# Hybrid state-space, attention and expert kernel on eight cores: which states are split, where the z projections stand, how many buffers silu(z) has

## The chip, the cores and the metric

The kernel runs on all 8 cores of one Trainium2 chip. The metric is the device time of the slowest core, in microseconds (us). There is one kernel launch; all tensors are fp32 unless said otherwise.

## The reference, cut to what matters

The input has 4 images of 128 channels on 64 x 64 points, so 4 sequences of 4096 tokens. Two stages of a selective state-space block (E = 256 channels, N = 16 states, 4 taps of a causal convolution) are followed by distance attention and a top-2 expert layer. The change lies in the state-space block:

```python
xm, z = split(un @ W_in[i])
xm = silu(causal_conv(xm, conv_w[i]) + conv_b[i])
dbl = xm @ W_xp[i]                       # R rows for dt, N for B, N for C
dt = softplus(dbl[..., :R] @ W_dt[i] + b_dt[i])
dA = exp(dt[..., None] * A)              # per channel and state
dBx = dt[..., None] * Bm[:, :, None, :] * xm[..., None]
h = dA_t * h + dBx_t                     # a scan over the 4096 tokens, per channel and state
y = einsum('ben,bn->be', h, C_t)
y = (y + Dp[i] * xm) * silu(z)
out = u + y @ W_out[i]
```

## The kernel before, in words

Tokens lie along the free axis in chunks of 512, channels on the 128 partitions; the 256 channels are two halves (`h` = 0, 1). Stage 0 computes 32 chunks (on every core all of them), stage 1 computes 8. Inside a chunk everything runs over the 16 states `n`. The order of work is written out by hand: each engine has its own loop `ssm` over the chunk's states, and tables of numbers (`PE_AT`, `ACT_AT`, `DVE_AT`, `POOL_AT`) say at which state the work that belongs to a neighbouring chunk is put in. Engines meet only through semaphores.

For state `n` of chunk `t`:

- VectorE (DVE), `inputs`: multiplies dt*x, which ScalarE (ACT) has copied to the PSUM pair `dtx_banks`, with the row of B (in `bc_ring`) into the PSUM pair `u_banks`, both halves in one instruction (L691). Then `scans` runs the recurrence for each half (L710), decay from `work`, input from `u_banks`, result back into `work`.
- A state in `SPLIT` shares this out: DVE makes the input of half 0 alone (L687), GpSimd (POOL) makes that of half 1 in SBUF, `up` (`split_input`, L788, up to three ahead in `UP_SLOTS`), and ACT writes the decay of half 1 into the second bank of `u_banks` (`decay_in_bank`, L593), which it may do once both scans of the state before are done. The scan of half 1 is then L706.
- ACT, `decays` (L587): exp(dt*A) into `work` for the state three ahead.
- POOL, `read_out` (L798): both halves of the scan's result times the row of C, into one of three `hc` buffers.
- TensorE (PE), `gather` (L423): adds `hc` to the PSUM pair `psum_y` by a product with the identity, two states after its own place in the loop (`LATE = 2`). So states 14 and 15 of a chunk are gathered at places 0 and 1 of the next chunk's loop.

Once a chunk, at places set by the tables: `conv` (L377; for chunk t + 2, in four halves at places 13, 14, 15 and 0 of the next), `gate` (L364, the z projection of chunk t + 1), `silu` (x and z silus of chunk t + 1, L529 and L536, between two table loads, at place 1 on ACT), `skip` (L416, the product with D that opens the sum in `psum_y`; it waits until the gating of the chunk before has read `psum_y`), `dbl`, `step`, `softplus`, `step_x` (dt*x, L223, on POOL), `scale_rows` (L213, on POOL), `place_dtx` (L567). `gated` (L718) on DVE multiplies the finished sum of chunk t - 1 with silu(z) after state 1 of chunk t; `finish` (L406) multiplies by W_out; `residual` (L723) adds.

B and C rows come back from DRAM by DMA from the sync engine's queue in groups of two states into four slots of `bc_ring` (`load_bc`); a load waits until the read-outs of the group in its slot are done.

In fp32 each matrix product appears in the profile as two records, so a `gather` of both halves is four.

Of the kernel before, what the change touches and what calls it, by code (L numbers as in the profile page):

```python
# [6 lines left out]
ALU = mybir.AluOpType  # L7
ACT = mybir.ActivationFunctionType
# [4 lines left out]
P = 128  # L13
CH = 512
# [7 lines left out]

BC_GROUP, BC_SLOTS, BC_COPIES = 2, 4, 16
LEAD = 3
SPLIT = (4, 5, 6, 9, 10, 11, 12, 13, 14, 15)
UP_SLOTS, UP_LEAD = 3, 2

OPEN = 1


SP_AT = dict(store_bc=6)
PE_AT = dict(skip=2, gate=(2, 3), dbl=4, step=(5, 5), finish=8, centre=8, var=9, conv=((13, 14), (15, 16)))
ACT_AT = dict(silu=1, rows=4, softplus=6, centred=8, rstd=10, normed=12, affine=14, kept=3)
DVE_AT = dict(gated=1, residual=9, statistics=10)
POOL_AT = dict(scale_rows=10, step_x=9)
LATE = 2


# [2 lines left out]
def hybrid_kernel(nc, x, bn_gamma, bn_beta, ln_gamma, ln_beta, W_in, conv_w, conv_b, W_xp, W_dt, b_dt, A_log, Dp,  # L41
# [9 lines left out]
    N = A_log.shape[2]  # L51
    NX = router_w.shape[1]
    HALVES = E // P
# [18 lines left out]
    with ExitStack() as ctx:  # L72
# [37 lines left out]
        S = {n: sem(n) for n in names}  # L110
# [13 lines left out]
        def sbs(name, shape, dt=F32):  # L124
            return stage_memory.enter_context(nc.sbuf_tensor(name, shape, dt))
# [5 lines left out]
        dt_s = sbs("dt_s", [P, 2, HALVES, CH])  # L131
        xm = sbs("xm", [P, 2, HALVES, CH])
        dtx = sbs("dtx", [P, 2, HALVES, CH])
        zs = sbs("zs", [P, 2, HALVES, CH])
        yg = sbs("yg", [P, HALVES, CH])
        up = sbs("up", [P, UP_SLOTS, CH])
        un = sbs("un", [P, 2, HIST + CH])
# [35 lines left out]
        psum_y, psum_u, psum_dtx, prep = bank[0:2], bank[2:4], bank[4:6], bank[6:8]  # L173
# [15 lines left out]
        def gate_bank(t, h):  # L189
            return psum_u[h] if t in FIRST else prep[h]  # L190
# [10 lines left out]
        def split_index(t, n):  # L201

            return t * len(SPLIT) + SPLIT.index(n)

        def decays_before(t, n):

            return t * (PAIRS - len(SPLIT)) + HALVES * n - sum(k < n for k in SPLIT)

        def scale_rows(engine, t):

            engine.wait_ge(S["rstd_ready"], OPEN + t + 1)
            engine.wait_ge(S["squares_ready"], OPEN + t + 1)
            engine.tensor_tensor(D[:, :], D[:, :], RS[:, :], ALU.mult).then_inc(S["scaled_rows"], 1)  # L213
# [49 lines left out]
        with nc.Block() as block:  # L263
# [78 lines left out]
            def _(pe):  # L342
                mm = pe.matmul
                AT = PE_AT

# [12 lines left out]
                def gate(t, h):  # L358

                    if t in FIRST:  # L360
                        pe.wait_ge(S["normed_ready"], OPEN + t + 1)
                    else:
                        pe.wait_ge(S[f"xm_ready{h}"], OPEN + t + 1)
                    mm(gate_bank(t, h)[:, :], w_z[:, h * P:(h + 1) * P], un[:, t % 2, HIST:HIST + CH],  # L364
                       start=True, stop=True).then_inc(S[f"z_ready{h}"], 1)

                def conv(t, h, taps):

                    if 0 in taps:
                        pe.wait_ge(S["normed_ready"], OPEN + t + 1)  # L370
                        if t in SECOND:
                            pe.wait_ge(S[f"xm_ready{h}"], OPEN + t)
                        elif h:
                            pe.wait_ge(S["dt_ready1"], OPEN + t)
                            pe.wait_ge(S["resid_done"], OPEN + max(t - 2, 0))
                    for k in taps:
                        last = mm(prep[h][:, :], w_cv[:, k, h * P:(h + 1) * P], un[:, t % 2, k:k + CH],  # L377
                                  start=k == 0, stop=k == TAPS - 1)
                    if TAPS - 1 in taps:
                        last.then_inc(S[f"conv_ready{h}"], 1)  # L380
# [46 lines left out]
                def ssm(s, q):  # L427
                    t = T0[s] + q
                    mid, norm = q + 1 < COUNT[s], q + 2 < COUNT[s]
                    for k in range(N):  # L430
                        if q and mid and k + N == AT["conv"][1][1]:
                            conv(t + 1, 1, HALF_TAPS[1])
                        if k == AT["skip"]:
                            skip(t)
                        if mid and k in AT["gate"]:
                            gate(t + 1, AT["gate"].index(k))
                        if mid and k == AT["dbl"]:
                            dbl(t + 1)
                        for h in range(HALVES):
                            if mid and k == AT["step"][h]:  # L440
                                step(t + 1, h)
                        if norm and k == AT["centre"]:
                            centre(t + 2)
                        if q and k == AT["finish"]:
                            finish(t - 1, t + 1 + mid)
                        if norm and k == AT["var"]:
                            var(t + 2)
                        for h in range(HALVES):
                            if norm and k in AT["conv"][h]:
                                conv(t + 2, h, HALF_TAPS[AT["conv"][h].index(k)])  # L450
                        if k >= LATE:
                            gather(t, k - LATE)
                        elif q:
                            gather(t - 1, N + k - LATE)

                for s in range(STAGES):
                    t0 = T0[s]
# [23 lines left out]
            def _(act):  # L481
                go = act.activation
                AT = ACT_AT
# [47 lines left out]
                def z_silu(t, h):  # L531

                    act.wait_ge(S[f"z_ready{h}"], OPEN + t + 1)
                    if t >= 2:
                        act.wait_ge(S["y_done"], OPEN + (t - 1) * HALVES)
                    go(zs[:, t % 2, h, :], gate_bank(t, h)[:, :], ACT.Silu).then_inc(S[f"zs_ready{h}"], 1)  # L536

                def silu(t):

# [36 lines left out]
                def decays(t, n):  # L576
# [5 lines left out]
                    for h in range(HALVES):  # L582
                        if n == 0:
                            act.wait_ge(S[f"dt_ready{h}"], OPEN + t + 1)
                        if h and n in SPLIT:
                            continue
# [51 lines left out]
                for s in range(STAGES):  # L638
                    t0 = T0[s]
# [33 lines left out]
            def _(dve):  # L673
                AT = DVE_AT
# [38 lines left out]
                def gated(t):  # L713

                    dve.wait_ge(S["sum_done"], OPEN + (t + 1) * N)
                    dve.wait_ge(S["out_ready"], OPEN + t)
                    for h in range(HALVES):
                        dve.tensor_tensor(yg[:, h, :], zs[:, t % 2, h, :], psum_y[h][:, :], ALU.mult).then_inc(S["y_done"], 1)  # L718

                def residual(t):  # L720

# [21 lines left out]
                for s in range(STAGES):  # L743
                    t0, end = T0[s], T0[s] + COUNT[s]
# [30 lines left out]
            @block.gpsimd  # L775
            def _(pool):
                TT = pool.tensor_tensor
                AT = POOL_AT

                def split_input(t, n):  # L780

                    i, g = split_index(t, n), t * N + n
                    pool.wait_ge(*bc_loaded(g // BC_GROUP))
                    pool.wait_ge(S["dtx_ready"], OPEN + t + 1)
                    if i >= UP_SLOTS:
                        back = (i - UP_SLOTS) // len(SPLIT), SPLIT[(i - UP_SLOTS) % len(SPLIT)]
                        pool.wait_ge(S["scan_done"], OPEN + (back[0] * N + back[1] + 1) * HALVES)
                    TT(up[:, i % UP_SLOTS, :], dtx[:, t % 2, 1, :], bc_row(g, 0), ALU.mult).then_inc(S["up_done"], 1)  # L788

                def read_out(t, n):  # L790

                    g = t * N + n
                    if n % BC_GROUP == 0:
                        pool.wait_ge(*bc_loaded(g // BC_GROUP))
                    if g >= HRING:
                        pool.wait_ge(S["sum_done"], OPEN + g - HRING + 1)
                    pool.wait_ge(S["scan_done"], OPEN + (g + 1) * HALVES)
                    TT(hc[:, g % HRING, :, :], work[:, g % WRING, :, :],  # L798
                       bc_row(g, 1).rearrange("p (o c) -> p o c", o=1).to_broadcast([P, HALVES, CH]), ALU.mult).then_inc(S["hc_done"], 1)

                def ssm(s, q):
                    t = T0[s] + q
                    mid, norm = q + 1 < COUNT[s], q + 2 < COUNT[s]
                    for n in range(N):
                        if norm and n == AT["scale_rows"]:
                            scale_rows(pool, t + 2)
                        if n + UP_LEAD in SPLIT:
                            split_input(t, n + UP_LEAD)
                        if mid and n == AT["step_x"]:
                            step_x(pool, t + 1)  # L810
                        read_out(t, n)

                for s in range(STAGES):
                    t0 = T0[s]
                    scale_rows(pool, t0 + 1)
                    for q in range(COUNT[s]):
                        ssm(s, q)

# [600 lines left out]
```

## Time and profile before

| | us |
|---|---|
| three runs, median (lowest to highest) | 2895.77 (2833.98 to 3050.02) |
| the profiled execution | 2833.38 |
| its span, slowest core | 2831.5 |
| spans of the eight cores | 2822.0 to 2831.5 |

The rows further down are of the core with the longest span. "Busy" is time in which an instruction of the engine ran; an idle time is printed with what ended it. A row of a timeline has the start and the length in us, and in brackets how long the engine had been idle before it and who released it. A wait for several semaphores is put down to the one that came last. Lines are those of the kernel before; in the changed kernel, lines behind the gates of PE (L437) stand one lower, and behind POOL's loop six.

### The profile page before, as it was taken

The page shows a single profiled execution, that of the slowest core. Times are in us where ns is not written, and L with a number is a line of the kernel's source. Part 1 is how long each engine was busy: PE and PEld are TensorE (multiplying, and loading weights), DVE is VectorE, ACT ScalarE, POOL GpSimd, SP SyncE. Part 2 cuts the span into 40 slices and gives each one's busy share as a digit, 9 for nine tenths or more (in the row PEclk, how much of TensorE's full clock was granted, in tenths as well). Part 3 has the DMA queues.
Part 4 walks back from the last instruction along what each step waited for, and adds up shares of the span by engine and source line. Part 5 has one row for each costly group of instructions (what it writes and reads, how often), then busy time and mean ns, then how long its engine had stood idle before and what let it go on. Part 6 is the DMA issues. An engine that isn't in the chain of part 4 may idle for free. (4 is left out here: it accounts for less than half of the span.)

```text
span 2831.5 us, 22034 instructions; the slowest of 8 cores (2822.0 to 2831.5 us)
## 1 busy us (share of the span) xinstructions
PE 2397.1 (85%) x5089; PEld 954.5 (34%) x5089; DVE 2475.0 (87%) x2542; ACT 1636.7 (58%) x2699; POOL 2131.8 (75%) x1136
## 2 busy tenths in 40 slices
PE   2888888888888888888888888875898887799999
PEld 1333333333333333333333333322333332344432
DVE  3899999999999999999999999994999999757764
ACT  2656565666656665666656666544566664466651
POOL 0788999899989999899989999893899999700000
PEclk9999999998999989998999989998889899999999
DMA  5767677676676767677676767672867666200000
GB/s 148 180 161 162 165 162 166 157 172 159 159 168 156 171 160 166 156 171 163 156 172 152 175 156 166 156 170 52 217 154 174 156 162 165 52 1 0 0 0 15
DMA packets 84210, 393.29 MB, mean 139 GB/s; under 512 B 18520, under 2 KB 21232, under 8 KB 42480
## 3 DMA queue, kind: packets, MB, share of 16 engines
q1 hardware_dynamic: 84080, 391.89, 59.4%
q8 instruction: 41, 0.67, 0.1%
q14 instruction: 89, 0.73, 0.1%
HBM read 348.87 MB, written 42.99 MB: 138 GB/s over the span
## 5 line engine op out<-in xcount | busy, mean ns | idle before, releaser
L798 POOL TENSOR_TENSOR hc<-work,bc_ring 128x1024 f32<-128x1024 f32 x640 | 1500.6, 2355 | 220.1 <-DVE work L710 155.3
L423 PE MATMUL y_banks<-hc,ident 128*128 128x512 f32 x2560 | 1363.6, 668 | 266.7 <-POOL hc L798 266.0
L710 DVE TENSOR_TENSOR_SCAN work<-work,kept,u_banks 128x512 f32<-128x512 f32 x770 | 962.8, 1273 | 19.9
L423 PEld LDWEIGHTS y_banks<-hc,ident 128*128 128x128 f32 x2560 | 510.3, 207 | 1051.3 <-issue 623.3
L587 ACT ACTIVATE work<-dt_s,A_s 128x512 f32<-128x512 f32 x880 | 593.3, 709 | 1.1 <-POOL hc L798 0.2
L593 ACT ACTIVATE u_banks<-dt_s,A_s 128x512 f32<-128x512 f32 x400 | 276.2, 690 | 464.7 <-DVE work L706 341.2
L788 POOL TENSOR_TENSOR up<-dtx,bc_ring 128x512 f32<-128x512 f32 x400 | 508.9, 1272 | 0.9 <-DMA bc_ring<-bc_rows_dram 0.9
L706 DVE TENSOR_TENSOR_SCAN work<-u_banks,kept,up 128x512 f32<-128x512 f32 x350 | 441.9, 1263 | 10.0 <-ACT u_banks L593 7.6
L377 PE MATMUL prep_banks<-un,w_cv 128*128 128x512 f32 x640 | 310.6, 612 | 25.1 <-ACT un L520 25.1
L691 DVE TENSOR_TENSOR u_banks<-dtx_banks,bc_ring 128x1024 f32<-128x1024 f32 x240 | 295.5, 1231 | 36.2 <-DMA bc_ring<-bc_rows_dram 22.6
L687 DVE TENSOR_TENSOR u_banks<-dtx_banks,bc_ring 128x512 f32<-128x512 f32 x400 | 270.4, 676 | 0.0
L536 ACT ACTIVATE zs<-prep_banks 128x512 f32<-128x512 f32 x76 | 45.4, 597 | 329.7 <-PE prep_banks L364 329.7
L377 PEld LDWEIGHTS prep_banks<-un,w_cv 128*128 128x128 f32 x640 | 130.7, 205 | 201.9 <-issue 184.3
L1185 ACT ACTIVATE e<-t0s,nk 128x512 f32<-128x512 f32 x128 | 91.9, 721 | 94.5 <-DVE t0s L1245 93.1
L710 DVE TENSOR_TENSOR_SCAN work<-work,cols,u_banks 128x512 f32<-128x512 f32 x110 | 137.6, 1273 | 2.8
L213 POOL TENSOR_TENSOR ln<-ln 128x512 f32<-128x512 f32 x38 | 48.2, 1268 | 106.5 <-ACT ln L514 106.5
L416 PE MATMUL y_banks<-xm,D_diag 128*128 128x512 f32 x160 | 79.1, 617 | 53.9 <-DVE yg L718 53.9
L529 ACT ACTIVATE xm<-prep_banks,evec 128x512 f32<-128x512 f32 x80 | 55.0, 687 | 109.5 <-PE prep_banks L377 109.1
L718 DVE TENSOR_TENSOR yg<-zs,y_banks 128x512 f32<-128x512 f32 x80 | 51.3, 683 | 75.0 <-PE y_banks L423 75.0
L1118 PE MATMUL y_banks<-QTs,KTs 128*128 128x512 f32 x176 | 91.9, 608 | 10.1 <-DVE t0s L1245 9.2
L1245 DVE TENSOR_TENSOR t0s<-y_banks,nq 128x512 f32<-128x512 f32 x88 | 60.3, 689 | 35.5 <-PE y_banks L1118 34.9
L223 POOL TENSOR_TENSOR dtx<-dt_s,xm 128x1024 f32<-128x1024 f32 x38 | 89.5, 2355 | 0.0
(203 smaller groups left out, 2063.0 us busy)
## 6 DMA issues: line engine op xcount, KB each, us to landing
bc_ring<-bc_rows_dram SPq DMA_DIRECT2D x320, 1024.0 KB, 7.6
bc_rows_dram<-xp_rows SPq DMA_DIRECT2D x40, 1024.0 KB, 10.7
X<-in_x_dram SPq DMA_DIRECT2D x5, 2048.0 KB, 17.9
work<-in_L_conv_conv_w_dram SPq DMA_DIRECT2D x2, 512.0 KB
out_dram<-X SPq DMA_DIRECT2D x4, 256.0 KB, 2.1
ew<-in_L_ffn_expert_w_dram SPq DMA_DIRECT2D x1, 512.0 KB
work<-in_L_conv_W_in_dram SPq DMA_DIRECT2D x2, 128.0 KB
w_z<-in_L_conv_W_in_dram SPq DMA_DIRECT2D x2, 128.0 KB
```

Of the source, the lines that this page charges most:

```text
L377: last = mm(prep[h][:, :], w_cv[:, k, h * P:(h + 1) * P], un[:, t % 2, k:k + CH], start=k == 0, stop=k == TAPS - 1)
L423: last = mm(psum_y[h][:, :], ident[:, :], hc[:, (t * N + n) % HRING, h, :], start=False, stop=n == N - 1)
L587: go(work[:, g % WRING, h, :], dt_s[:, t % 2, h, :], ACT.Exp, scale=A_s[:, stage_of(t) * HALVES + h, n:n + 1]).then_inc(S["decay_ready"], 1)
L593: go(psum_u[1][:, :], dt_s[:, t % 2, 1, :], ACT.Exp, scale=A_s[:, stage_of(t) * HALVES + 1, n:n + 1]).then_inc(S["decay_banked"], 1)
L687: dve.tensor_tensor(psum_u[0][:, :], psum_dtx[0][:, :], bc_row(g, 0), ALU.mult).then_inc(S["inputs_done"], 1)
L691: dve.tensor_tensor(u_banks[:, :, :], dtx_banks[:, :, :], row, ALU.mult).then_inc(S["inputs_done"], 1)
L706: dve.tensor_tensor_scan(slot, psum_u[1][:, :], up[:, i % UP_SLOTS, :], first, ALU.mult, ALU.add).then_inc(S["scan_done"], 1)
L710: dve.tensor_tensor_scan(slot, slot, psum_u[h][:, :], first, ALU.mult, ALU.add).then_inc(S["scan_done"], 1)
L788: TT(up[:, i % UP_SLOTS, :], dtx[:, t % 2, 1, :], bc_row(g, 0), ALU.mult).then_inc(S["up_done"], 1)
L798: TT(hc[:, g % HRING, :, :], work[:, g % WRING, :, :], bc_row(g, 1).rearrange("p (o c) -> p o c", o=1).to_broadcast([P, HALVES, CH]), ALU. ...
L1118: mm(bank[k % 3][:, :], KTs[:, k * P:(k + 1) * P], part(QTs, c), start=True, stop=True).then_inc(S["scores_ready"], 1)
L1185: go(e1[:, k % 2, :], t0s[:, k % 2, :], ACT.Exp, bias=nk2[:, k:k + 1], scale=2.0).then_inc(S["inner_exp_done"], 1)
```

## The change

The split states stay ten, but other ones: 1, 3, 4, 6, 8, 9, 11, 12, 14, 15 instead of 4, 5, 6 and 9 to 15. Since POOL makes an `up` two states ahead, the one of state 1 is made at the end of the chunk before, or ahead of the loop for a stage's first chunk. On POOL `step_x` moves from place 9 to 10 and `scale_rows` from 10 to 11. On PE both `gate` products stand at place 2, ahead of `skip`. `zs` has three buffers, so that silu(z) waits for the gating one chunk further back.

```diff
-SPLIT = (4, 5, 6, 9, 10, 11, 12, 13, 14, 15)
+SPLIT = (1, 3, 4, 6, 8, 9, 11, 12, 14, 15)
...
-PE_AT = dict(skip=2, gate=(2, 3), dbl=4, step=(5, 5), finish=8, centre=8, var=9, conv=((13, 14), (15, 16)))
+PE_AT = dict(gate=(2, 2), skip=2, dbl=4, step=(5, 5), finish=8, centre=8, var=9, conv=((13, 14), (15, 16)))
...
-POOL_AT = dict(scale_rows=10, step_x=9)
+POOL_AT = dict(scale_rows=11, step_x=10)
...
-        zs = sbs("zs", [P, 2, HALVES, CH])
+        zs = sbs("zs", [P, 3, HALVES, CH])
...
+                        for h in range(HALVES):
+                            if mid and k == AT["gate"][h]:
+                                gate(t + 1, h)
                         if k == AT["skip"]:
                             skip(t)
-                        if mid and k in AT["gate"]:
-                            gate(t + 1, AT["gate"].index(k))
...
-                    if t >= 2:
-                        act.wait_ge(S["y_done"], OPEN + (t - 1) * HALVES)
-                    go(zs[:, t % 2, h, :], gate_bank(t, h)[:, :], ACT.Silu).then_inc(S[f"zs_ready{h}"], 1)
+                    if t >= 3:
+                        act.wait_ge(S["y_done"], OPEN + (t - 2) * HALVES)
+                    go(zs[:, t % 3, h, :], gate_bank(t, h)[:, :], ACT.Silu).then_inc(S[f"zs_ready{h}"], 1)
...
                         if n + UP_LEAD in SPLIT:
                             split_input(t, n + UP_LEAD)
+                        elif mid and n + UP_LEAD - N in SPLIT:
+                            split_input(t + 1, n + UP_LEAD - N)
...
                     scale_rows(pool, t0 + 1)
+                    for n in range(UP_LEAD):
+                        if n in SPLIT:
+                            split_input(t0, n)
```

TensorE around the border of two chunks, before; the first rows are the last convolutions and gathers, L416 is the skip product, L364 the gates (`w_z`), L389 the `dbl` product:

```order
L377 MATMUL prep_banks<-un,w_cv 128x512 x2
L423 MATMUL y_banks<-hc,ident 128x512 x4
L416 MATMUL y_banks<-xm,D_diag 128x512 x2
L364 MATMUL prep_banks<-un,w_z 128x512
L423 MATMUL y_banks<-hc,ident 128x512 x2
L364 MATMUL prep_banks<-un,w_z 128x512
L423 MATMUL y_banks<-hc,ident 128x512 x2
L389 MATMUL prep_banks<-xm,w_xp 40x512 x2
```

The same place now:

```order
L377 MATMUL prep_banks<-un,w_cv 128x512 x2
L423 MATMUL y_banks<-hc,ident 128x512 x4
L364 MATMUL prep_banks<-un,w_z 128x512 x2
L416 MATMUL y_banks<-xm,D_diag 128x512 x2
L423 MATMUL y_banks<-hc,ident 128x512 x4
L389 MATMUL prep_banks<-xm,w_xp 40x512 x2
```

Both gates have moved ahead of the skip product, and the two gathers that stood between and behind them follow it together.

GpSimd from the `up` of state 11 to the start of the next chunk, before (`hc` is a read-out, `up` a split input, `dtx` is step_x, `ln` scale_rows):

```order
L788 TENSOR_TENSOR up<-dtx,bc_ring 128x512
L223 TENSOR_TENSOR dtx<-dt_s,xm 128x1024
L798 TENSOR_TENSOR hc<-work,bc_ring 128x1024
L213 TENSOR_TENSOR ln<-ln 128x512
L788 TENSOR_TENSOR up<-dtx,bc_ring 128x512
L798 TENSOR_TENSOR hc<-work,bc_ring 128x1024
L788 TENSOR_TENSOR up<-dtx,bc_ring 128x512
L798 TENSOR_TENSOR hc<-work,bc_ring 128x1024
L788 TENSOR_TENSOR up<-dtx,bc_ring 128x512
L798 TENSOR_TENSOR hc<-work,bc_ring 128x1024
L788 TENSOR_TENSOR up<-dtx,bc_ring 128x512
L798 TENSOR_TENSOR hc<-work,bc_ring 128x1024 x5
```

Now, from the `up` of state 12 (the one of state 11 and read-out 9 stand ahead of it):

```order
L789 TENSOR_TENSOR up<-dtx,bc_ring 128x512
L223 TENSOR_TENSOR dtx<-dt_s,xm 128x1024
L799 TENSOR_TENSOR hc<-work,bc_ring 128x1024
L213 TENSOR_TENSOR ln<-ln 128x512
L799 TENSOR_TENSOR hc<-work,bc_ring 128x1024
L789 TENSOR_TENSOR up<-dtx,bc_ring 128x512
L799 TENSOR_TENSOR hc<-work,bc_ring 128x1024
L789 TENSOR_TENSOR up<-dtx,bc_ring 128x512
L799 TENSOR_TENSOR hc<-work,bc_ring 128x1024 x2
L789 TENSOR_TENSOR up<-dtx,bc_ring 128x512
L799 TENSOR_TENSOR hc<-work,bc_ring 128x1024 x2
```

The read-out between `dtx` and `ln` is that of state 10 now and was that of state 9. The last `up` is that of the next chunk's state 1, and it stands between the read-outs of states 14 and 15.

ScalarE at the start of a chunk, from the copy that places dt*x to the first decay behind the silus, before (L540 and L614 load tables, L529 and L536 are the x and z silus):

```order
L567 COPY dtx_banks<-dtx 128x1024
L587 ACTIVATE work<-dt_s,A_s 128x512 x3
L573 COPY kept<-work 128x4
L540 ACT_TABLE_LOAD
L529 ACTIVATE xm<-prep_banks,evec 128x512 x2
L536 ACTIVATE zs<-prep_banks 128x512 x2
L614 ACT_TABLE_LOAD
L587 ACTIVATE work<-dt_s,A_s 128x512 x2
L573 COPY kept<-work 128x4
L593 ACTIVATE u_banks<-dt_s,A_s 128x512
```

The same place now:

```order
L568 COPY dtx_banks<-dtx 128x1024
L588 ACTIVATE work<-dt_s,A_s 128x512
L594 ACTIVATE u_banks<-dt_s,A_s 128x512
L588 ACTIVATE work<-dt_s,A_s 128x512
L574 COPY kept<-work 128x4
L541 ACT_TABLE_LOAD
L530 ACTIVATE xm<-prep_banks,evec 128x512 x2
L537 ACTIVATE zs<-prep_banks 128x512 x2
L615 ACT_TABLE_LOAD
L588 ACTIVATE work<-dt_s,A_s 128x512 x2
L594 ACTIVATE u_banks<-dt_s,A_s 128x512
```

The decay of state 1 into the bank (L594) now stands ahead of the table load and the silus, and that of state 3 behind them.

## Rows read from the trace of the kernel before

**Rows 1.** The page, busy us of each engine, share of the span, instructions.

```profile
PE 2397.1 (85%) x5089; PEld 954.5 (34%) x5089; DVE 2475.0 (87%) x2542; ACT 1636.7 (58%) x2699; POOL 2131.8 (75%) x1136
```

**Rows 2.** Waits of DVE, 130 to 1960 us: us in total, times, longest.

```profile
DVE yg L718 <- PE y_banks L423: 58.7, 31, 4.6
DVE work L706 <- ACT u_banks L593: 6.7, 30, 0.2
```

**Rows 3.** Waits of DVE, 2030 to 2400 us, in the second stage.

```profile
DVE yg L718 <- PE y_banks L423: 11.6, 6, 2.3
DVE work L706 <- POOL up L788: 2.7, 8, 0.4
DVE work L706 <- ACT u_banks L593: 1.4, 6, 0.2
```

**Rows 4.** Timeline of DVE over one chunk: start, us, instruction, idle before.

```profile
1005.48 1.23 DVE L691 TENSOR_TENSOR u_banks<-dtx_banks,bc_ring 128x1024 f32<-128x1024 f32 x1
...
1014.69 1.28 DVE L718 TENSOR_TENSOR yg<-zs,y_banks 128x512 f32<-128x512 f32 x2 [1.74 <-PE y_banks L423]
1015.90 1.23 DVE L691 TENSOR_TENSOR u_banks<-dtx_banks,bc_ring 128x1024 f32<-128x1024 f32 x1
...
1025.44 1.28 DVE L706 TENSOR_TENSOR_SCAN work<-u_banks,cols,up 128x512 f32<-128x512 f32 x1 [0.17 <-ACT u_banks L593]
1026.64 0.67 DVE L687 TENSOR_TENSOR u_banks<-dtx_banks,bc_ring 128x512 f32<-128x512 f32 x1
...
1029.72 0.68 DVE L687 TENSOR_TENSOR u_banks<-dtx_banks,bc_ring 128x512 f32<-128x512 f32 x1
...
1032.92 1.23 DVE L691 TENSOR_TENSOR u_banks<-dtx_banks,bc_ring 128x1024 f32<-128x1024 f32 x1
...
1036.74 1.23 DVE L691 TENSOR_TENSOR u_banks<-dtx_banks,bc_ring 128x1024 f32<-128x1024 f32 x1
...
1040.38 0.68 DVE L687 TENSOR_TENSOR u_banks<-dtx_banks,bc_ring 128x512 f32<-128x512 f32 x1
...
1063.42 1.23 DVE L691 TENSOR_TENSOR u_banks<-dtx_banks,bc_ring 128x1024 f32<-128x1024 f32 x1
```

**Rows 5.** Timeline of POOL, second half of the same chunk.

```profile
1048.81 1.26 POOL L213 TENSOR_TENSOR ln<-ln 128x512 f32<-128x512 f32 x1
1050.03 1.26 POOL L788 TENSOR_TENSOR up<-dtx,bc_ring 128x512 f32<-128x512 f32 x1
1051.26 2.33 POOL L798 TENSOR_TENSOR hc<-work,bc_ring 128x1024 f32<-128x1024 f32 x1
...
1061.86 11.59 POOL L798 TENSOR_TENSOR hc<-work,bc_ring 128x1024 f32<-128x1024 f32 x5
```

**Rows 6.** The page, DMA issues: count, KB each, median us to landing.

```profile
bc_ring<-bc_rows_dram SPq DMA_DIRECT2D x320, 1024.0 KB, 7.6
```

**Rows 7.** Timeline of PE, second half of the same chunk.

```profile
1048.89 2.71 PE L423 MATMUL y_banks<-hc,ident 128*128 128x512 f32 x4 [3.86 <-POOL hc L798]
1053.64 3.56 PE L423 MATMUL y_banks<-hc,ident 128*128 128x512 f32 x4 [2.05 <-POOL hc L798]
1057.04 1.88 PE L377 MATMUL prep_banks<-un,w_cv 128*128 128x512 f32 x4
1058.76 1.88 PE L423 MATMUL y_banks<-hc,ident 128*128 128x512 f32 x4
```

**Rows 8.** Two us of PE: busy (records), granted clock, DMA share, GB/s.

```profile
1053.00:1055.00 2.00, 1.36 (x2) 0.50 0.93 205
```

**Rows 9.** Timeline of ACT, the silus and what follows them in that chunk.

```profile
1018.91 0.60 ACT L536 ACTIVATE zs<-prep_banks 128x512 f32<-128x512 f32 x1 [6.96 <-PE prep_banks L364]
...
1022.10 1.28 ACT L614 ACT_TABLE_LOAD   x1
1023.40 1.33 ACT L587 ACTIVATE work<-dt_s,A_s 128x512 f32<-128x512 f32 x2
...
1024.72 0.68 ACT L593 ACTIVATE u_banks<-dt_s,A_s 128x512 f32<-128x512 f32 x1
```

More of the change, by code:

```diff
@@ L717, in gated @@
                     for h in range(HALVES):
-                        dve.tensor_tensor(yg[:, h, :], zs[:, t % 2, h, :], psum_y[h][:, :], ALU.mult).then_inc(S["y_done"], 1)
+                        dve.tensor_tensor(yg[:, h, :], zs[:, t % 3, h, :], psum_y[h][:, :], ALU.mult).then_inc(S["y_done"], 1)
                 def residual(t):
```

## The prediction

> **What bounds the kernel now.** I read the page's busy line first. VectorE (DVE) is busy 87% of the span, TensorE (PE) 85%, GpSimd (POOL) 75% [rows 1]. No engine is plainly the bound, and the share mixes a long scan stage with a short attention tail in which POOL rests. So the second view is the list of DVE's waits inside the scan stages. In the first stage it lost 58.7 us before the gating (L718) in 31 places and 6.7 us before the scan of the split half (L706) in 30 places [rows 2]; in the second stage 11.6 us in 6 places, 2.7 us for `up` and 1.4 us for the decay [rows 3]. One of the 31 is the 4.6 us wait at the end of the stage. That leaves 54.1 us in 30 chunks and 11.6 us in 6: 65.7 us in 36 chunks, 1.83 us each. Nothing else stops DVE in the middle of the stages, so DVE is the bound there, and each chunk has one real hole.
>
> The third view is the timeline of one chunk on DVE. The chunk begins at 1005.48 and the next one at 1063.42: 57.94 us, of which 1.74 is the wait at the gating [rows 4] and about 0.2 the wait for a decay. Without both a chunk would take 56.0 us.
>
> Why is the sum of the chunk before late? POOL's timeline: from state 9 on it never rests, and the last three read-outs of the chunk come out of a block of five that starts at 1061.86 [rows 5]. A read-out advances POOL by 11.59/5 = 2.31 us, an `up` by 1.23 (1050.03 to 1051.26), scale_rows by 1.22. So POOL's backlog grows over states 9 to 15, all split, each with its `up`, and with step_x and scale_rows in the same stretch. PE's timeline shows what that does: it waits 3.86 us for the read-out of state 9 and 2.05 us for that of state 10 and starts the latter at 1053.64 (48.2 us into the chunk); its four records take 3.40 us, since the clock granted there is 0.50, the 1.2 GHz level [rows 7, 8]. Then come four half convolutions and five gathers, 36 records at 1.72 us for four (1057.04 to 1058.76): 15.5 us, until 1072.5. The gating starts at 1072.69. So at the gating the wait ends with PE, which works off what POOL held back 20 us earlier; POOL itself has finished state 15 at 1061.86 + 3 x 2.31 = 1068.8.
>
> **The change, part by part.** All times below count from a chunk's first DVE instruction.
>
> *DVE's own work.* Ten split states remain, so every duration stays. What can change is the cost of neighbours. Unsplit to unsplit 3.82 us (1032.92 to 1036.74), split to split 3.08, split to unsplit 3.20, unsplit to split 3.64 [rows 4]. Before a chunk has 4, 8, 2 and 2 of these, after 0, 4, 6 and 6. Four pairs of 3.82 + 3.08 = 6.90 become four of 3.20 + 3.64 = 6.84: 0.2 us less in a chunk at most, and nothing is taken for it. The chunk without waits stays at 56.0 us. The gating comes earlier, though: after one unsplit and one split state, at 3.64 + 3.20 = 6.84, where before it was wanted at 7.5.
>
> *POOL.* Adding the pitches, DVE finishes state 8 at 31.6. POOL has caught up by then (its sum per chunk, 16 x 2.31 + 10 x 1.23 + 2.32 + 1.22 = 52.8 us, leaves 3.2 us, which fall before states 2, 3, 5 and 8). From there it runs unbroken: read-out 8, `up` 11, read-out 9, `up` 12, step_x, read-out 10 take 3 x 2.31 + 2 x 1.23 + 2.32 = 11.7 us, so read-out 10 is ready at 43.4, not at 48.1. On to read-out 15, with `up` 1 of the next chunk now ahead of it: 1.22 + 3 x 1.23 + 5 x 2.31 = 16.5, at 59.9, which is 3.9 into the next chunk, not 5.4. The added `up` costs read-out 15 its 1.23 us and is paid. Its other wait is the next chunk's rows in `bc_ring`. Their load is released by read-out 9 (37.5) and lands after 7.6 us in the median [rows 6], so it is there at about 45, 11 us early; if it were not, read-out 15 and all of the gating would wait behind it.
>
> *PE.* From gather 10 on it has 40 records (six gathers, four half convolutions), 17.2 us at full clock. Starting at 43.5 they end at 60.7, 4.7 into the next chunk. The other bound is read-out 15: 3.9 + 1.72 and a hand-over of 0.17, 5.8. To the first the clock adds something the trace shows only for the old rhythm: gather 10 took 3.40 instead of 1.72, a loss of 1.7. By that row the sum is ready at 4.7 + 1.7 + 0.2 = 6.6, before 6.84: no wait. The bounds: full clock throughout, also no wait; gather 10 and the convolution behind it both at 1.2 GHz, a loss of 3.4, ready at 8.3, a wait of 1.5. I take the nearest row but charge 0.2 us a chunk, since the margin is 0.2 to 0.3 and the second stage, without its statistics instruction on DVE, has a chunk 0.6 shorter.
>
> PE pauses from about 39.3 to 43.5 before gather 10; in [rows 7] the burst after the pause of 3.86 took 2.71 us for its four records and that after the further pause of 2.05 took 3.56, against 1.88 where it worked on without one. The Trainium skill, "TensorE: Matmul & The Clock Gate", section "HAM oscillation", says that matmul bursts with waits between them make the engine fall back to its slow clock each time. By that rule, the trace agrees in kind: both bursts after a pause are slow. It speaks against this change, which makes the last pause longer, and what it would give is the first rival below.
>
> *Gate matmuls ahead of the skip product, three zs buffers.* Before, the z silus waited for gates behind the skip, which waited for the gating: ScalarE (ACT) stood 6.96 us before the first one [rows 9]. Now the gates wait for xm_ready alone, and zs for a buffer that has long been free. But the silu block stands on ACT behind the decay of state 1, now split and waiting for the end of state 0. The chain, with the steps of [rows 9]: 3.7 end of state 0; 0.65 decay into the bank, 0.65 next decay, 0.1 the kept copy, 1.3 table load, 1.35 for two x silus of a decay's size: 7.75. The second gate 0.86 and its tail of 0.16, the second z silu 0.6: 9.4. Table load 1.3, two decays 1.24, decay of state 3 into the bank 0.68: 12.6. DVE wants it at 3.64 + 3.20 + 1.21 (the gating, 1014.69 to 1015.90) + 3.64 = 11.7 and the first two instructions of state 3, 3.20 - 1.28 = 1.9: 13.6. Margin 1.0, so it costs nothing, and the 0.2 us waits for decays go. If PE runs the two gates at 1.2 GHz (+1.7), that cover is gone and 0.7 us comes on the path. The skip, now after the gates, ends near 10.6 and gather 0 at 12.3; POOL needs that only for read-out 3 at 14.9.
>
> The Trainium skill, "ScalarE: Activation LUTs", section "What ACT_TABLE_LOAD costs", gives 2.66 us for a switch with its drain. With two switches in the chain that would make it 2.7 us longer, 1.7 beyond the margin in each of 36 chunks, and the gain would shrink to some 10 us. Here the next activation starts 1.30 us after the load starts [rows 9], so the measurement decides.
>
> *Startup and ends of stages.* The DMA wait, the convolutions and the last gating (4.6 us) keep their chains: DVE's last scan, one read-out, one gather. Nothing gained.
>
> **The sum.** Gone: 65.7 at the gating, 6.7 + 1.4 = 8.1 for decays, 2.7 for `up` in the second stage (POOL is no longer late) and some 0.8 in the first stage's first chunks: 77 us. Left or new: 36 x 0.2 = 7. Net 70. The profiled execution took 2833.4 us (span 2831.5 and 1.9 around it), so 2764. It lies at the low end of the three runs shown (2834 to 3050, median 2896), whose spread is larger than the effect; I forecast for executions like the profiled one.
>
> **Rivals.**
> *The clock keeps half of it.* The longer pause makes two groups run at 1.2 GHz: 1.5 us remain at each gating, 77 - 36 x 1.5 = 23 us gained, 2810. For: the pause grows from 2.05 to 4.2 us. Against: the work behind it starts 4.7 us earlier and is not cut up again.
> *The silu block is late.* The decay of state 3 arrives 0.7 us late in each chunk: 2764 + 36 x 0.7 = 2789. For: ACT now waits for state 0 ahead of it. Against: the margin of 1.0 and a PE that has just worked 17 us without a pause.
> *No change.* A period of 58 us may be held by the coupling of clock and pause itself, or POOL is late elsewhere: 2833.
> *Slower.* Place: PE's block from gather 10. The saving of 77/36 = 2.15 us a chunk is used up when the sum is ready at 9.0, so when the clock costs 4.1 us, 10 of the 40 records at 1.2 GHz. With 16 such records (6.9 us) the wait is 4.9, 2.8 more than saved: 2833 + 100 = 2933. For: DVE, POOL and PE are coupled, a late gating delays everything. Against: before no more than about four records in this block are slow.
>
> **How the numbers follow.** Forecast 0.60, clock keeps half 0.18, silu block 0.07, no change 0.09, slower 0.06. A measurement of this kernel can tell about 2%, 57 us: faster than 2777. The forecast and small misses of it make 0.64 faster, 0.30 within, 0.06 slower. The floor is 2833 - 77 = 2756, less the 0.2 us of pitch in 36 chunks (7), rounded: 2750. The upper end takes in the first two rivals and nearly the third: 2825.
>
> **What would show it.** Right: chunk period 56.0 to 56.3; the wait at the gating under 0.4 a chunk; POOL idle some 3 us a chunk in small pieces; gather 10 starting near 43.5; ACT's wait before the z silus under 1 us instead of 7 and 2. Wrong: waits at the gating of over 1 us behind a PE at 1.2 GHz; a DVE wait before L707 at state 3 released by ACT; a read-out 15 that waits for DMA.

## The result and the profile after

The changed kernel takes 2768.34 us (median of 6 runs, 2767.63 to 2855.01). Against the kernel before, whose six runs reach from 2829.55 to 3050.02, the ratio is 0.9776 with a 95% interval of 0.9763 to 0.9788: 2.2% faster, 62 us on 2830.

Some executions of these kernels take longer, with a lower granted clock on some cores, and the one profiled with that result is such a one, so lowest times and ratios without them are compared. The rows below are of a second profile of the same kernel (`after_again`), from core 7; its span is 2763.2 us against 2831.5 before. First the page's busy line (of that run's slowest core), then the spans of the cores. It answers to [rows 1]: the busy time of DVE and POOL is what it was, within 12 us; the span around it is shorter.

```profile
PE 2352.6 (84%) x5089; PEld 936.9 (34%) x5089; DVE 2463.8 (88%) x2542; ACT 1634.0 (59%) x2699; POOL 2128.0 (76%) x1136
```

```profile
core 0: 2784.1 us, clock 0.945
...
core 7: 2763.2 us, clock 0.955
```

DVE's waits in the first stage, 130 to 1920 us (us in total, times, longest), against [rows 2]:

```profile
DVE yg L719 <- PE y_banks L423: 23.4, 17, 4.6
```

The wait for a decay, 6.7 us in 30 places before, is not in the list any more. Of the 17 waits at the gating one is the 4.6 us at the end of the stage, as before. The other 16 hold 18.8 us, in 30 chunks. The second stage, 1960 to 2370 us, against [rows 3]:

```profile
DVE yg L719 <- PE y_banks L423: 6.6, 6, 1.8
```

So 65.7 us of waiting at the gating have become 18.8 + 6.6 = 25.4 us. DVE's timeline shows where they are. Two chunks, begun at 1032.77 and 1089.65, against [rows 4]:

```profile
1032.77 1.23 DVE L692 TENSOR_TENSOR u_banks<-dtx_banks,bc_ring 128x1024 f32<-128x1024 f32 x1
...
1040.81 1.28 DVE L719 TENSOR_TENSOR yg<-zs,y_banks 128x512 f32<-128x512 f32 x2 [1.23 <-PE y_banks L423]
...
1089.65 1.23 DVE L692 TENSOR_TENSOR u_banks<-dtx_banks,bc_ring 128x1024 f32<-128x1024 f32 x1
...
1096.56 1.28 DVE L719 TENSOR_TENSOR yg<-zs,y_banks 128x512 f32<-128x512 f32 x2
```

The first chunk waits 1.23 us at its gating and the second does not wait at all, and so it goes on, in turn, in the first stage. In the second stage waits of 1.8 and 0.7 us alternate. Without the wait the chunk takes 1089.65 - 1032.77 - 1.23 = 55.65 us. Two chunks together, from the gating at 1040.81 to the one at 1153.44, take 112.63 us, or 56.3 each, against 58.0 before.

PE's timeline says why one chunk waits and the other does not. These are the blocks from gather 10 on, that of the waiting chunk first, against [rows 7]:

```profile
1020.63 3.78 PE L423 MATMUL y_banks<-hc,ident 128*128 128x512 f32 x4 [3.85 <-POOL hc L799]
1024.21 2.83 PE L377 MATMUL prep_banks<-un,w_cv 128*128 128x512 f32 x4
1026.87 1.88 PE L423 MATMUL y_banks<-hc,ident 128*128 128x512 f32 x4
...
1037.17 3.60 PE L423 MATMUL y_banks<-hc,ident 128*128 128x512 f32 x8
1040.61 1.88 PE L364 MATMUL prep_banks<-un,w_z 128*128 128x512 f32 x4
...
1077.51 3.56 PE L423 MATMUL y_banks<-hc,ident 128*128 128x512 f32 x4 [3.85 <-POOL hc L799]
1080.91 1.88 PE L377 MATMUL prep_banks<-un,w_cv 128*128 128x512 f32 x4
...
1092.93 3.60 PE L423 MATMUL y_banks<-hc,ident 128*128 128x512 f32 x8
```

Both begin behind the same pause of 3.85 us. From 1020.63 to 1026.87 the first needs 6.24 us for eight records, 2.8 more than the 3.44 of the full clock; from 1077.51 to 1080.91 and 1082.63 the second loses 1.7. The difference shows in the clock granted to PE. A row gives a stretch of 2 us: its length, busy us and records, clock, DMA share, GB/s; against [rows 8]:

```profile
1022.00:1024.00 2.00, 2.00 (x3) 0.50 0.02 4
1024.00:1026.00 2.00, 2.00 (x4) 0.50 0.43 57
...
1080.00:1082.00 2.00, 2.00 (x5) 0.82 0.00 0
1082.00:1084.00 2.00, 2.00 (x6) 1.00 0.83 184
```

In the first block the convolution still runs at 1.2 GHz, in the second it has the full clock soon after its start. Before, every chunk was of one kind, with a wait of some 1.8 us.

ACT around the silus of the chunk that waits, against [rows 9]:

```profile
1036.53 0.69 ACT L594 ACTIVATE u_banks<-dt_s,A_s 128x512 f32<-128x512 f32 x1 [3.33 <-DVE work L711]
...
1039.26 1.27 ACT L530 ACTIVATE xm<-prep_banks,evec 128x512 f32<-128x512 f32 x2
1041.66 0.60 ACT L537 ACTIVATE zs<-prep_banks 128x512 f32<-128x512 f32 x1 [1.14 <-PE prep_banks L364]
1042.52 0.60 ACT L537 ACTIVATE zs<-prep_banks 128x512 f32<-128x512 f32 x1 [0.26 <-PE prep_banks L364]
1043.14 1.28 ACT L615 ACT_TABLE_LOAD   x1
1044.43 1.33 ACT L588 ACTIVATE work<-dt_s,A_s 128x512 f32<-128x512 f32 x2
1045.76 0.69 ACT L594 ACTIVATE u_banks<-dt_s,A_s 128x512 f32<-128x512 f32 x1
```

The wait of 6.96 us ahead of the z silus has become 1.14. The decay of state 3 is written at 1046.45 and DVE scans with it at 1047.54, 1.1 us later. In the chunk that does not wait ACT writes it at 1102.72 (1102.05 + 0.67) and DVE scans at 1103.30, 0.6 us later:

```profile
1103.30 1.26 DVE L707 TENSOR_TENSOR_SCAN work<-u_banks,kept,up 128x512 f32<-128x512 f32 x1
```

### The profile page after: what moved, and what is told of

The parts are those of the page before. It is cut to its first block and busy times, and to the rows that moved or that the text cites. A ratio compares the mean times of both kernels' runs of the same rounds, so it can differ in the third digit from the quotient of the medians.

```text
span 2834.9 us, 22032 instructions; the slowest of 8 cores (2773.8 to 2834.9 us)
## 1 busy us (share of the span) xinstructions
PE 2428.0 (86%) x5089; PEld 965.1 (34%) x5089; DVE 2463.4 (87%) x2542; ACT 1634.9 (58%) x2699; POOL 2128.6 (75%) x1136
## 5 line engine op out<-in xcount | busy, mean ns | idle before, releaser
L423 PE MATMUL y_banks<-hc,ident 128*128 128x512 f32 x2560 | 1291.7, 637 | 280.7 <-POOL hc L799 280.6
L423 PEld LDWEIGHTS y_banks<-hc,ident 128*128 128x128 f32 x2560 | 488.6, 200 | 1017.5 <-issue 558.2
L594 ACT ACTIVATE u_banks<-dt_s,A_s 128x512 f32<-128x512 f32 x400 | 276.4, 691 | 780.7 <-DVE work L711 562.9
L588 ACT ACTIVATE work<-dt_s,A_s 128x512 f32<-128x512 f32 x880 | 600.7, 709 | 0.9
L377 PE MATMUL prep_banks<-un,w_cv 128*128 128x512 f32 x640 | 327.1, 640 | 21.4 <-ACT un L521 21.4
L377 PEld LDWEIGHTS prep_banks<-un,w_cv 128*128 128x128 f32 x640 | 137.3, 215 | 210.9 <-issue 193.5
L1124 PE MATMUL y_banks<-QTs,KTs 128*128 128x512 f32 x176 | 109.5, 714 | 8.0 <-DVE t0s L1251 7.1
L1262 DVE TENSOR_TENSOR acc<-acc,probs 128x512 f32<-128x512 f32 x120 | 81.5, 682 | 2.2 <-ACT probs L1199 2.1
L364 PE MATMUL prep_banks<-un,w_z 128*128 128x512 f32 x152 | 74.6, 613 | 10.1 <-ACT xm L530 10.1
L416 PE MATMUL y_banks<-xm,D_diag 128*128 128x512 f32 x160 | 78.5, 615 | 4.9 <-DVE yg L719 4.9
```

What stands on the lines that cost most here:

```text
L423: last = mm(psum_y[h][:, :], ident[:, :], hc[:, (t * N + n) % HRING, h, :], start=False, stop=n == N - 1)
L588: go(work[:, g % WRING, h, :], dt_s[:, t % 2, h, :], ACT.Exp, scale=A_s[:, stage_of(t) * HALVES + h, n:n + 1]).then_inc(S["decay_ready"], 1)
L594: go(psum_u[1][:, :], dt_s[:, t % 2, 1, :], ACT.Exp, scale=A_s[:, stage_of(t) * HALVES + 1, n:n + 1]).then_inc(S["decay_banked"], 1)
L1124: mm(bank[k % 3][:, :], KTs[:, k * P:(k + 1) * P], part(QTs, c), start=True, stop=True).then_inc(S["scores_ready"], 1)
```

## The experiments

Three theories were to be told apart. Mine: three things belong together. POOL's even load lets PE's block begin 4.7 us earlier; the gates' place on PE keeps the split of states 1 and 3 from costing anything on ACT; what is left at the gating is PE's clock. First rival: one of the parts alone is the gain. Second rival: what is left at the gating is POOL's last read-out, not the clock.

### The changed kernel again, and the parts alone

**after_again** is the kernel itself, for a second profile.

> The changed kernel itself, for a profile of an undisturbed execution and as the base of the others. My theory: chunk period 56.0 to 56.6, waits at the gating (L719) some 10 to 35 us in all in the middle of the stages, none for a decay or an up; 2768 us. Rival (the period is held by coupling of clock and pause): one fixed wait in every chunk, as in the kernel before.

Measured: 2771.73 us, ratio 0.9787 (0.9756 to 0.9817) against the kernel before. The waits are those shown above: 25 us, none for a decay. The rival's fixed wait in every chunk is not there.

**split_only** takes the new `SPLIT` and `POOL_AT`, and leaves PE's order and zs as before:

```diff
-SPLIT = (4, 5, 6, 9, 10, 11, 12, 13, 14, 15)
+SPLIT = (1, 3, 4, 6, 8, 9, 11, 12, 14, 15)
...
-POOL_AT = dict(scale_rows=10, step_x=9)
+POOL_AT = dict(scale_rows=11, step_x=10)
...
```

> The new SPLIT and POOL_AT alone; skip ahead of the gates at places 2 and 3, two zs buffers, as before. My theory: the gates stand behind the skip, which waits for the gating to end at 8.1; second gate 13.7, second z silu 14.3, table 15.6, two decays 16.9, decay of state 3 into the bank 17.5, wanted by DVE at 13.6: a new wait of 3 to 4 us before L707 at state 3, released by ACT, in each of 36 chunks; 2880 to 2910 us, slower than before. Rival (POOL's even load is the whole gain and the order on PE does not matter): 2765 to 2785.

Measured: 2901.78 us, ratio 1.0231 (1.0208 to 1.0255): slower than before by 2.3%. DVE's waits of the first stage, without the one at its end, name the place:

```profile
DVE work L706 <- ACT u_banks L593: 116.3, 30, 3.9
DVE yg L718 <- PE y_banks L423: 4.4, 15, 1.2
```

One row of DVE's timeline, state 3 of a chunk:

```profile
1047.89 1.28 DVE L706 TENSOR_TENSOR_SCAN work<-u_banks,cols,up 128x512 f32<-128x512 f32 x1 [3.82 <-ACT u_banks L593]
```

The spread of the split states takes the gating's waits nearly away and brings a new wait of 3.9 us a chunk, for ACT. ACT in turn stands before its z silus until the gates behind the skip product are done. So POOL's even load alone is a loss.

**skip_first** keeps the three buffers and only puts the skip ahead of the gates again.

```diff
-PE_AT = dict(gate=(2, 2), skip=2, dbl=4, ...
+PE_AT = dict(skip=2, gate=(2, 3), dbl=4, ...
```

> The changed kernel with the old order on PE (skip, gate, gather 0, gate) and three zs buffers. My theory: the order alone is what the new split states need, the third buffer does nothing: 2895 to 2905 us, as with two buffers, and 3 to 4 us before L707 at state 3. Rival (the third buffer carries part of it): under 2870 us.

Measured: 2927.31 us in the median, lowest 2898.34; ratio 1.0205 (1.0111 to 1.0298). The profile (core 3) has the same wait of 3.9 us a chunk:

```profile
DVE work L706 <- ACT u_banks L593: 116.5, 30, 3.9
```

So the third buffer carries none of it.

**zs2** is the opposite: the changed kernel with two buffers.

```diff
-                    if t >= 3:
-                        act.wait_ge(S["y_done"], OPEN + (t - 2) * HALVES)
-                    go(zs[:, t % 3, h, :], ...
+                    if t >= 2:
+                        act.wait_ge(S["y_done"], OPEN + (t - 1) * HALVES)
+                    go(zs[:, t % 2, h, :], ...
```

> The changed kernel with two zs buffers again, gates still ahead of the skip. My theory: the z silu of half 0 then waits for the gating's end at about 8.1, and its gate matmul ends at 8.1 to 8.6 anyway, so nothing changes: 2765 to 2775 us. Rival (the third buffer is needed): the z silus wait for each gating, 0.5 us or more come on the path of state 3 in every chunk, 2786 us or more.

Measured: lowest 2769.49 us, ratio 0.9768 (0.974 to 0.9796), that of the changed kernel. ACT's timeline shows that the second buffer's wait is there and has no consequence: in every other chunk the z silus wait for the gating.

```profile
1096.88 1.09 ACT L537 ACTIVATE zs<-prep_banks 128x512 f32<-128x512 f32 x2 [1.67 <-DVE yg L719]
```

This chunk's decay of state 3 is still written 1.05 us before DVE scans with it, and DVE's waits have none for a decay. The third buffer is not needed for the time measured.

**gates_only** has the gates ahead and three buffers, with the old `SPLIT` and `POOL_AT`.

```diff
-PE_AT = dict(skip=2, gate=(2, 3), dbl=4, ...
+PE_AT = dict(gate=(2, 2), skip=2, dbl=4, ...
```

> The gates ahead of the skip and three zs buffers alone, with the old SPLIT and POOL_AT. My theory: the wait at the gating stays near 1.8 us a chunk, since PE is still late from the read-outs of states 9 and 10; the 0.2 us waits for a decay at state 4 go; 2818 to 2833 us. Rival (the z projections' place is what gained): under 2790 us and gating waits under 0.5 us a chunk.

Measured: 2831.7 us, ratio 0.9989 (0.9977 to 1.0002), no difference. DVE's waits of the first stage, without the one at its end:

```profile
DVE yg L719 <- PE y_banks L423: 60.2, 30, 2.1
```

The waits for a decay are gone, and the gating waits 2.0 us on average where it waited 1.8. A chunk still takes 58.0 us: what was saved at state 4 came back at the gating, which still waits for PE's block.

**pool_at_old** asks whether the two numbers in `POOL_AT` do anything.

```diff
-POOL_AT = dict(scale_rows=11, step_x=10)
+POOL_AT = dict(scale_rows=10, step_x=9)
```

> The changed kernel with step_x and scale_rows back at places 9 and 10 on POOL. My theory (read-outs 9 and 10 set when PE's block begins): read-out 9 is ready at 39.8 instead of 37.5 and read-out 10 at 44.7 instead of 43.5, PE's 40 records begin 1.2 us later, so each gating waits 1.2 us more: 0.6 on the mean becomes 1.3 to 1.8, 2790 to 2810 us. Rival (only the sum of POOL's work in a chunk counts, not its order): 2765 to 2775 us.

Measured: lowest 2805.38 us, median 2817.7, ratio 0.9859 (0.9784 to 0.9934). I compare single cores of the profiles: core 1 has a span of 2780.8 us against 2759.3 to 2767.9 on the cores of the changed kernel measured beside it (`after_third`), some 17 us more, and at the gating

```profile
DVE yg L719 <- PE y_banks L423: 36.9, 20, 2.1
```

in place of 18.8 in 16. Two of three chunks now wait, 2.1 and 1.8 us in turn, and every third does not:

```profile
1047.96 1.26 DVE L719 TENSOR_TENSOR yg<-zs,y_banks 128x512 f32<-128x512 f32 x2
1105.35 1.29 DVE L719 TENSOR_TENSOR yg<-zs,y_banks 128x512 f32<-128x512 f32 x2 [1.77 <-PE y_banks L423]
```

The order of POOL's work counts as forecast, but a little less: the mean wait is 1.2 us, not 1.3 to 1.8.

### Is the rest the clock?

**warm** lets PE work in the pause before gather 10, with four products whose result is thrown away.

```diff
+                        if norm and k == 12:
+                            pe.wait_ge(S["var_ln"], OPEN + t + 3)
+                            for _ in range(4):
+                                mm(prep[0][:, :], w_cv[:, 0, 0:P], xm[:, t % 2, 0, :], start=True, stop=True)
```

> The changed kernel plus four products (eight records) on PE between the gathers of states 9 and 10, into a bank of prep that the next convolution overwrites; their result is thrown away. They fill the pause of some 4 us. My theory (what is left at the gating is the clock, two kinds of chunk in turn, one with 2.8 us lost behind the pause and a wait of 1.2, one with 1.7 lost and none): gather 10 and the convolution behind it run at the full clock, no wait is left in the middle of the stages, about 20 us less than the changed kernel, 2745 to 2752 us. Rival (the remaining wait is read-out 15 coming late from POOL): 2768 us and the same waits.

Measured: lowest 2738.74 us, median 2751.84, ratio 0.9677 (0.9621 to 0.9732); the spans of die 0 in the profile are 2732.2 to 2737.0. PE's timeline on core 1 (the row L452 is the added work):

```profile
1059.11 3.60 PE L452 MATMUL prep_banks<-xm,w_cv 128*128 128x512 f32 x8
1063.13 1.98 PE L423 MATMUL y_banks<-hc,ident 128*128 128x512 f32 x4 [0.42 <-POOL hc L803]
1065.21 1.99 PE L377 MATMUL prep_banks<-un,w_cv 128*128 128x512 f32 x4
```

Gather 10 takes 1.98 us, not 3.56 or 3.78. DVE's waits in the first stage:

```profile
DVE yg L723 <- PE y_banks L423: 5.1, 2, 4.6
```

Only the end of the stage is left, and 0.5 us once. More work on PE has made the kernel shorter, and the rival, POOL's last read-out, is out: it was not touched. The gain in the lowest times, 29 us, is more than the 20 forecast. Some 24 us of it are waits at the gating. A chunk that did not wait also takes 55.54 us from gating to gating, where two of the changed kernel take (112.63 - 1.23)/2 = 55.70; why is open.

**before_warm** does the same to the kernel before: four products ahead of gather 9, two ahead of gather 10.

```diff
+                        if norm and k in (11, 12):
+                            pe.wait_ge(S["var_ln"], OPEN + t + 3)
+                            for _ in range(4 if k == 11 else 2):
+                                mm(prep[0][:, :], w_cv[:, 0, 0:P], xm[:, t % 2, 0, :], start=True, stop=True)
```

> The kernel before plus four thrown-away products on PE ahead of the gather of state 9 and two ahead of that of state 10. It asks whether the 1.8 us at each gating before were the clock's 1.7 or POOL's lateness. If the clock's part alone decides: PE's 40 records end at 1053.6 + 17.2 = 1070.8, wanted at 1070.9, so nearly the whole wait goes: 2770 to 2780 us. If POOL's lateness leaves a wait of its own (read-out 15 late): over 2800 us.

Measured: lowest 2786.61 us, above the 2770 to 2780 expected; ratio 0.9828 (0.9734 to 0.9923); spans of 2780.8 to 2784.8 on the eight cores. DVE's waits in the first stage, without the one at its end:

```profile
DVE yg L722 <- PE y_banks L423: 15.7, 30, 0.6
DVE work L710 <- ACT u_banks L597: 6.7, 30, 0.2
```

The wait at the gating falls from 1.8 to 0.53 us a chunk, by less than the 1.7 expected, and each chunk keeps its wait for a decay. So two conditions made the wait before: POOL's lateness put PE's block where it had no slack, and the slow clock at its start made it 1.7 us longer. Taking away either of them alone removes most of the wait. These products take some 46 us off the kernel before (lowest times 2832.19 and 2786.61 on that chip), nearly three quarters of the change's 62, with POOL's order, the split states and the gates as they were.

**conv_early** replaces the thrown-away work by useful work: un is made one state earlier, and each half convolution moves one place ahead, the first of them in front of gather 10.

```diff
-PE_AT = dict(..., conv=((13, 14), (15, 16)))
+PE_AT = dict(..., conv=((12, 13), (14, 15)))
-ACT_AT = dict(..., normed=12, ...)
+ACT_AT = dict(..., normed=11, ...)
-POOL_AT = dict(scale_rows=11, step_x=10)
+POOL_AT = dict(scale_rows=10, step_x=10)
```

> The changed kernel with scale_rows at place 10 on POOL, normed at place 11 on ACT and the four half convolutions at places 12 to 15 instead of 13 to 16. My theory: un is ready at about 41.3, so two products of the convolution run in the pause before gather 10 and PE's block behind gather 10 is four records shorter: no gating waits, 2745 to 2755 us. Rival: scale_rows ahead of an up and of read-out 10 makes POOL late (1.2 us on gather 10, nothing on its sum), or the clock falls elsewhere: 2765 us or more.

Measured: lowest 2740.53 us, median 2821.51, ratio 0.965 (0.9561 to 0.9738). PE's timeline on core 0:

```profile
1057.11 1.98 PE L423 MATMUL y_banks<-hc,ident 128*128 128x512 f32 x4 [1.56 <-POOL hc L799]
1060.78 1.98 PE L377 MATMUL prep_banks<-un,w_cv 128*128 128x512 f32 x4 [1.69 <-ACT un L521]
1064.17 1.98 PE L423 MATMUL y_banks<-hc,ident 128*128 128x512 f32 x4 [1.41 <-POOL hc L799]
```

The pause of 3.85 us is now two, of 1.69 and 1.41, and neither is followed by slow records. This run does not show how much of its gain is the clock: four records have also left the block behind gather 10, which alone is 1.72 us, more than the wait of 1.23. It was measured again beside the changed kernel.

**conv_early_again** and **after_third**:

> The kernel of conv_early once more, beside the changed kernel on one chip. My theory: no wait left at the gating in the middle of the stages, DVE's own 55.5 to 55.7 us a chunk: 2738 to 2746 us, 0.9 to 1.1% under the changed kernel. Rival (the first measurement was low by chance): within 0.3% of the changed kernel.

> The changed kernel once more, as the base of these runs: 2766 to 2772 us.

Measured: conv_early_again 2745.9 us (lowest 2742.88), ratio 0.9623 (0.9527 to 0.9718); after_third lowest 2769.82, median 2788.13, ratio 0.9749 (0.9621 to 0.9878). The intervals overlap; the profiled spans do not: 2731.1 to 2741.1 us on the eight cores against 2759.3 to 2767.9. The gating's waits in the first stage on core 6:

```profile
DVE yg L719 <- PE y_banks L423: 5.1, 2, 4.6
```

It is some 27 us or 1% under the changed kernel, about as fast as warm (lowest 2740.53 and 2738.74 on one chip) and without thrown-away work.

## Why the prediction was right, and where it was not

The time, 2768 against 2764, and the sign were right. By its steps:

- *What bounds.* Right: DVE's own work of a chunk plus one hole at the gating, made by PE.
- *POOL.* Right: read-out 10 sets gather 10, which was to begin near 43.5 us into the chunk. In the profile it begins at 1077.51 - 1032.77 - 1.23 = 43.5.
- *Gates, ACT's chain.* Right as far as the x silus, which were to end at 7.75 and end at 1039.26 + 1.27 - 1032.77 = 7.76. The z silus were to end at 9.4. They end at 9.9 in the chunk that does not wait, since the second gate begins behind the first at 8.1 (1096.88 + 0.86 - 1089.65) and not at 7.75, and at 10.4 in the other, where the gates stand behind gathers 14 and 15. The margin before state 3 is 0.6 us in the first, 1.1 in the second, where DVE's own wait has moved state 3 too (1.0 forecast). That it costs nothing holds. That the gates' place is what protects it was not a term of the sum; split_only and skip_first show its size, 3.9 us a chunk. That the third buffer does nothing follows from zs2; the prediction had counted it with the gates and not apart.
- *PE's clock.* The mechanism was named, the size was off. "I take the nearest row but charge 0.2 us a chunk" is the step: it measured 25.4/36 = 0.7 us a chunk. The nearest row, a loss of 1.7 us and no wait, is right for every second chunk (gating at 1096.56, 6.9 into the chunk). The other loses 2.8 us, between the row and my bound of 3.4, and waits 1.23. The rival "The clock keeps half of it" is thus nearly true of half the chunks (1.5 us forecast). One of the prediction's own signs of being wrong, a wait of over 1 us behind a PE at 1.2 GHz, came in every second chunk, and of its signs of being right "under 0.4 a chunk" did not. warm shows that nearly all of this wait is the clock.
- *DVE's own work.* That "nothing is taken for it" was too little: the chunk without waits fell from 57.94 - 1.74 - 0.17 = 56.03 to 55.65, 0.38 us, 14 us in 36 chunks. The forecast saw at most 0.2 in it, from the four kinds of neighbours. The two timelines put it elsewhere. 0.11 belongs to the wait for the decay: state 4 took 3.36 us, 0.28 more than the 3.08 of its kind, where the profile prints 0.17. From the last state to the next chunk 0.08 went (3.37 to 3.29), and two split states ahead of the gating and the residual took 0.14 less together than the 3.20 of their kind. The neighbours gave almost nothing, since three of the four unsplit pairs before took 3.72 to 3.75, not 3.82.
- *The sum.* Gating 65.7 - 25.4 = 40, decays 8, the second stage's `up` 3, DVE's own work 14: 65 us, against the 68 between the two spans on core 7, the longest of the eight before, and 62 between the lowest times of the two kernels. The forecast of 70 had 18 us too much at the gating and 14 too little in DVE's work. That they nearly cancelled, so that the total came out closer than its terms, is luck.

## What to carry to other kernels

When a wait ends with an engine that has been working without a pause, look back to where its unbroken block began and what held that up; here that was 20 us earlier and on a third engine. One chunk is not every chunk: here two kinds alternated, and a term read from one was right for half of them. Moving load between engines evenly is worth something only if each in-order queue it passes still serves its most urgent reader first: the same spread lost 2.3% with one skip product ahead of two gates. And a pause on TensorE can be paid twice, once as a pause and once as slow records behind it, as that of 3.85 us was here; useful work moved into the pause took away the waits that were left.

## What the runs showed of the hardware

A pause of 3.85 us before a block on PE was followed by 6.2 us for eight records in one chunk and by 5.1 in the next (3.40 + 1.72), with the same instructions and the same pause, in turn over the first stage. In pool_at_old the waits at the gating repeat every three chunks. Two pauses of 1.69 and 1.41 us with four records between them were followed by no slow records, 1.98 us for four each time. The Trainium skill, "TensorE: Matmul & The Clock Gate", section "HAM oscillation", tells of matmul bursts that start slow behind each wait. By that rule, the traces agree for the pause of 3.85 us: the cost is paid again in each chunk, and it goes when the wait is filled. The bursts behind 1.41 to 1.69 us did not start slow. Added products, 3.4 us of them in each chunk, shortened a kernel whose PE is busy 84% of the time, by 29 us in the lowest runs (2767.63 to 2738.74).
